# Four buffers of four key tiles for turned probabilities, where there were three of six

## The edit

The two constants that set how many `turned` buffers there are and how many key tiles each holds. Together they held 18 key tiles before and hold 16 after. The functions `runs`, `turns` and `run_before`, the steps made from them and the planned order follow from the constants.

```diff
-BUFFERS = 3
+BUFFERS = 4
...
-MAX_RUN = 6
+MAX_RUN = 4
```

## The computation

```python
latent = x @ w_kv_down
k, v   = split(latent @ w_kv_up)                 # 16 heads of 64
q      = x @ w_q
att    = softmax(where(causal, q @ k.T * 64**-0.5, -inf))
x      = layernorm(x + (att @ v) @ w_out)
# fq: FP4 (E2M1) quantise and dequantise in blocks of 16 along the last dimension
gate, y = fq(x) @ fq(w_gate).T, fq(x) @ fq(w_up).T
x      = layernorm(x + fq(silu(gate) * y) @ fq(w_down).T)
```

## The kernel as it stood

| what | value |
|---|---|
| median of three runs | 953.5 us (953.41 to 954.09) |
| the profiled execution's own time | 947.98 us |
| its span in the profile | 946.2 us, 25142 instructions |
| granted TensorE clock, mean | 0.98 |
| TensorE matmul busy | 863.9 us (91%), x9993 |
| TensorE weight loads busy | 541.7 us (57%) |
| VectorE busy | 717.7 us (76%) |
| ScalarE busy | 658.1 us (70%) |
| GpSimd busy | 428.9 us (45%) |
| scores matmuls, L946 | 304.4 us |
| values matmuls, L991 | 257.0 us, x2304 |
| turns, L971 | 189.3 us, x4352 |

### Its profile

How to read it: one execution, slowest core, us unless ns; L and a number is a source line. 1 busy time by engine, 2 the same in 40 slices (tenths; PEclk the granted TensorE clock), 3 DMA queues, 4 the chain that set the end, 5 groups by cost and what they waited for, 6 DMA issues and landing times.

```text
span 946.2 us, 25142 instructions
## 1 busy us (share of the span) xinstructions
PE 863.9 (91%) x9993; PEld 541.7 (57%) x9993; DVE 717.7 (76%) x1596; ACT 658.1 (70%) x1849; POOL 428.9 (45%) x704
## 2 busy tenths in 40 slices
PE   7899999999989999999999999999999998989653
PEld 4556576556655565646665566546655665656443
DVE  2887768877787778777688777877688579998874
ACT  2887667876678667777688667776687578886442
POOL 0454634545354634544343534563443437447221
PEclk9999999999999999999999999999999999999875
DMA  2000000000000000000000000000000000000000
GB/s 84 10 2 2 7 1 8 2 2 7 7 3 1 7 2 8 2 1 8 7 2 1 7 7 3 1 7 2 8 2 2 2 4 2 1 1 13 6 18 11
DMA packets 10115, 6.46 MB, mean 7 GB/s; under 512 B 784, under 2 KB 10000, under 8 KB 10000
## 3 DMA queue, kind: packets, MB, share of 16 engines
q1 hardware_dynamic: 10000, 4.85, 1.8%
HBM read 3.75 MB, written 1.05 MB: 5 GB/s over the span
## 4 chain that ended last, share of the span: by engine, by line
PE 77%; DVE 9%; ACT 5%; POOL 5%; issue 3%; DMA 1%; SPq 0%; ACTq 0%; POOLq 0%; DVEq 0%
PE y_ps L991 24%; PE bank L946 23%; PE bank L971 14%; PE bank L916 6%; ACT probs L680 4%; POOL probs L615 3%; PE bank L928 3%; PE bank L1005 3%; DVE negmax L763 2%; DVE turned L756 2%; PE bank L1086 2%; POOL x_lat L628 1%; PE bank L1076 1%; DVE ffn L823 1%; DMA resid<-in_L_attn_x_dram 1%
## 5 line engine op out<-in xcount | busy, mean ns | idle before, releaser
L615 POOL TENSOR_SCALAR probs<-probs,scales 128x512 f32<-128x512 f32 (+3 forms) x640 | 393.8, 644 | 430.3 <-DVE scales L792 384.9
L680 ACT ACTIVATE probs<-bank,negmax 128x512 f32<-128x512 f32 (+3 forms) x640 | 393.3, 628 | 36.6 <-DVE negmax L763 31.8
L763 DVE TENSOR_REDUCE negmax<-bank 128x1 f32<-128x512 f32 (+3 forms) x640 | 353.1, 601 | 44.2 <-PE bank L954 28.4
L946 PE MATMUL bank<-kT,qT 64*128 64x512 f32 (+3 forms) x1280 | 304.4, 559 | 14.4 <-ACT probs L680 5.2
L991 PE MATMUL y_ps<-turned,v 128*64 128x256 f32 (+1 forms) x2304 | 257.0, 371 | 0.7 <-DVE turned L756 0.5
L756 DVE COPY turned<-bank 128x512 f32<-128x512 f32 (+1 forms) x287 | 183.6, 654 | 71.4 <-PE bank L971 70.5
L971 PEld LDWEIGHTS bank<-ident,probs 64*128 64x128 f32 x4352 | 164.7, 139 | 109.2 <-issue 91.8
L654 ACT COPY turned<-bank 128x512 f32<-128x512 f32 (+1 forms) x289 | 158.3, 565 | 92.8 <-PE bank L971 89.9
L991 PEld LDWEIGHTS y_ps<-turned,v 128*64 128x64 f32 x2304 | 158.6, 137 | 99.2 <-issue 30.0
L971 PE MATMUL bank<-ident,probs 64*128 64x64 f32 x4352 | 189.3, 226 | 24.9 <-issue 20.7
L680 ACT ACTIVATION_READ_ACCUMULATOR probs<-bank,negmax 128x1 f32 x640 | 132.6, 207 | 0.0
(11 more groups left out here) (93 smaller groups left out, 529.4 us busy)
## 6 DMA issues: line engine op xcount, KB each, us to landing
resid<-in_L_attn_x_dram SPq DMA_DIRECT2D x2, 512.0 KB, 4.9
out_dram<-ffn SPq DMA_DIRECT2D x8, 128.0 KB, 1.8
w_qp<-in_L_attn_w_q_dram SPq DMA_DIRECT2D x8, 64.0 KB, 2.0
w_kp<-in_L_attn_w_kv_up_dram SPq DMA_DIRECT2D x8, 64.0 KB, 2.8
w_vp<-in_L_attn_w_kv_up_dram SPq DMA_DIRECT2D x8, 64.0 KB, 2.0
w_op<-in_L_attn_w_out_dram SPq DMA_DIRECT2D x8, 64.0 KB, 1.8
ffn<-in_L_ffn_w_down_dram SPq DMA_DIRECT2D x1, 176.0 KB, 3.1
ffn<-in_L_ffn_w_gate_dram SPq DMA_DIRECT2D x1, 128.0 KB, 3.2
```

The source lines that it names most:

```text
L615: pool.tensor_scalar(row, row, scales[:, g, t, h, c:c + 1], 1.0, ALU.mult, ALU.mult).then_inc(rows_scaled, 1)
L680: act.activation(probs_of[g][:, t, h, a:a + m], banks[bank_of(use, h)][:, 0:m], ACT.Exp, bias=negmax[:, g, t, h, c:c + 1], scale=1.0, accu ...
L763: dve.tensor_reduce(negmax[:, g, t, h, c:c + 1], banks[bank_of(use, h)][:, 0:m], AX.X, ALU.max, negate=True).then_inc(max_ready, 1)
L946: ins = pe.matmul(into[h][:, 0:m], qT[rows, i * P:(i + 1) * P], kT[rows, a:a + m], start=True, stop=not end)
```

## Measured

The kernel now needs 2.2% less time.

The changed kernel took 931.51 us, the median of four runs (930.91 to 931.92), against 953.45 us for the kernel before beside it: a ratio of 0.9775, with a 95% interval of 0.9754 to 0.9796. That is 22 us faster.

The account below looks back on a forecast made before the run. TensorE, busy 95.99 of 100 us, was taken to set the time. Forty more runs at 0.25 us (10 us), less some back to back and 1 to 2 us for finer steps, left about 5 us more: 958.5 us, range 951 to 965.

Parts of the forecast that it names:

- More depth in the turned buffers has almost nothing to take away.: Attention on TensorE: waits before probabilities-times-values matmuls for turned tiles total only 0.5 us, so deeper buffers save almost nothing.
- Finer steps, worth 1 to 2 us.: Attention: shorter runs give the ring's readers and the plan finer steps, saving 1 to 2 us.
- The sentence on the other side: Faster case: short runs merged, finer values matmuls spare ring waits, attention hands over sooner; about 949 us; chance of faster 0.25.
- The work stays what it was.: Attention: the turned pairs, and so turns, copies, maxima and matmuls, stay the same in number.
- 120 runs become 160.: Attention: runs of key tiles rise from 15 to 20 for each pair of heads, 120 to 160 in all.
- 25 to 30 more of them stand alone, at 0.25 us each.: TensorE in attention: forty more runs would cost 10 us, but 10 to 15 may be planned back to back.
- The 0.25 us for a stretch.: TensorE: fixed cost of a run alone between scores and turns, 0.16 us after values plus 0.09 us on scores.
- The end of attention.: End of attention: in the faster case it hands over sooner to the feed-forward part; no separate size given.

## Afterwards

### Why the prediction was wrong

It foretold 958.5 us, within 951 to 965 us, and slower as the likeliest side. The kernel took 931.5 us, 22 us less than before. The main cause of that is the shorter run of key tiles, by the order that it gives: values steps, which need no bank of the ring, are ready sooner and stand more finely between the turns and scores, which do need banks, so TensorE stands still for less time. With the run of four alone and three buffers the kernel took 931.06 us; with four buffers of four, and in the plan alone the values steps held back to where runs of six would have put them, it took 953.97 us.

- **"More depth in the turned buffers has almost nothing to take away."** True of depth: two buffers of six were 0.2% slower than three of six, and three of four did as well as four of four. But the evidence given was the wait ahead of the values matmuls, 0.5 us, and that was the wrong wait: after the change it was 3.4 us, in a quicker kernel. TensorE's idle time stood ahead of turns and scores, 4.0 us in each steady pair of heads, most of it under "issue", which names no releaser. **This is the step that failed**: a stretch with TensorE busy for 96% was taken as one with next to nothing to win, the waits for banks of the ring were not looked at, and what finer steps would save of them was put at 1 to 2 us without a reason. Over the third to the seventh pair of heads the idle time was 22.7 us before and 10.2 us after. All 47 of its gaps over 0.1 us before ended 0.10 or 0.15 us after a ring bank had been read out, 19.0 us of them by an exponential on ScalarE and 3.5 us by a copy on VectorE.
- **"Finer steps, worth 1 to 2 us."** This was the right mechanism at about a tenth of its size: 14.7 us in those five pairs, 12.5 of them idle time, and 2.8 us in each steady pair. The sentence on the other side named it too, but took it to 949 us, not to 931.5 us. The kernel's own file had a better price: its scheduler lays out the order against the seven banks, and by its lengths the last step ended at 935.8 us before and at 921.4 us after, known before any launch.
- **The work stays what it was.** Right: 9993 matmuls and 863.9 against 863.8 us of busy TensorE.
- **120 runs become 160.** Right. **25 to 30 more of them stand alone, at 0.25 us each.** Wrong in the count. In the laid out order the values stretches rose from 104 to 124, but many came to lie beside another step of their own kind, an output or input projection, so the stretches of such steps rose only from 128 to 137. At 0.25 us that is about 2 us instead of 6 to 8, in all eight pairs.
- **The 0.25 us for a stretch.** The two parts of it are seen again in the changed kernel (1.88 us for sixteen values matmuls up to the next turn; 0.91 us for a scores step ahead of a turn and 1.06 us ahead of values). As a cost of the whole it never showed: the busy time of a steady pair fell, from 100.0 to 99.4 us, with 34 changes in place of 32, and two buffers of eight, with 25 changes fewer than before in the whole plan, took 968.2 us. If there is such a cost, it was far smaller than the waits. The 0.6 us of busy time is unexplained. The Trainium skill ("Perfetto Trace Analysis", "Tensor Engine Instruction (MATMUL, LD_WEIGHTS)") says that the end of a TensorE instruction is estimated and not observed, so a small shift between busy and idle may be the record's; no run here shows whether it is.
- **The end of attention.** It hands over hardly better: from the last pair's projections to the end it took 215.7 us before and 214.7 us after.

What stays open: by the traces of the third to the seventh pair, exponentials ended 19.0 us of the gaps over 0.1 us before and 9.9 us after, VectorE's copies 3.5 us and none. That is who gave back the last bank, and not what a faster engine would have saved. With the exponentials cut to a quarter in both kernels they were still 19.0 us apart (939.0 and 920.0 us), their steady pairs 1.8 us in place of 2.8 us, and most of the idle time left in the slower one ended with exponentials that had waited for VectorE's maxima; why the part from the last pair on then differed by 4.3 us in place of 1.0 us was not looked into. That the ring's limit is what makes the difference is shown by the gaps and, in the scheduler's reckoning alone, by a ring without limit (885.3 and 886.2 us); no run had a ring of another size, and with nine banks the reckoning puts runs of six ahead. So that four is the better length holds for this ring and this scheduler. The 6 us between the traces' difference and that of the medians are not accounted for either.

### What to carry to other kernels

Where an engine is 96% busy and stages share a ring, follow its few idle gaps to the buffer that came free just before each, above all those under "issue"; they may be worth more than the engine's own overheads. Steps that need nothing of the scarce resource are filler: cut them small enough that one is ready whenever the resource runs out, and plan them there. A large one doesn't help, wherever it stands, as long as its own operands are still being made. Where a scheduler in the kernel's file lays out the order, compare the ends of the two plans before anything is launched. When a change has two constants, try them apart: here the length of a run was worth 22 us and the number of buffers 0.2% or less.

### What was not expected of the hardware

The granted clock of TensorE fell early in some executions and not in others, with nearly the same program up to there. In the kernel before with short exponentials (in the first two pairs it has the same plan and the same exponentials), the stretch from 20 to 40 us, and twelve scores matmuls in it:

```profile
20.00:40.00 20.00, 18.46 (x150) 9.16 (x146) 14.80 (x33) 14.22 (x47) 4.10 (x8) 0.91 0.04 11
```

```profile
32.74 4.12 PE L952 MATMUL bank<-kT,qT 64*128 64x512 f32 x12 [0.79 <-ACT probs L681]
```

and the same in the profiled execution of the kernel before:

```profile
20.00:40.00 20.00, 18.15 (x166) 9.62 (x164) 16.32 (x39) 15.66 (x51) 4.11 (x8) 1.00 0.05 11
```

```profile
32.17 2.42 PE L946 MATMUL bank<-kT,qT 64*128 64x512 f32 x12 [0.79 <-ACT probs L680]
```

The same twelve matmuls, after the same wait of 0.79 us, took 4.12 us where the granted clock of the stretch was 0.91, so part of it at the lower level of 1.2 GHz, and 2.42 us at 1.00, all of it at 2.4 GHz. The second pair of heads began at 107.4 us in the one and at 103.9 us in the other. This is as large as the effect of many a change, so periods in the steady part, where the clock was 1.00 in every trace, were the safer thing to compare. Such early stretches may be part of the 6 us that the traces above leave open, as the profiled execution of the kernel before had none; no trace of its slower executions shows it.
